# Attention on one core: q.k matmuls of two key steps together, then the value matmuls of two

### What does this kernel compute?

```python
# T = 2048, C = 512, N = 16 heads, K = 4 key/value heads, G = 4, H = 32
q = rms_norm(jnp.dot(x, q_kernel)); k = rms_norm(jnp.dot(x, k_kernel)); v = jnp.dot(x, v_kernel)
# rotary embedding on q and k
logits = jnp.einsum('btkgh,bskh->bkgts', q * scale, k)
probs = jax.nn.softmax(logits.astype(jnp.float32), axis=-1)
encoded = jnp.einsum('bkgts,bskh->btkgh', probs, v)
return jnp.dot(encoded.reshape(B, T, N * H), out_kernel)
```

### What was edited?

TensorE's order in the loop over n. Both halves of a step's q.k matmuls now stand together. The value matmuls come at odd n, for steps n - 3 and n - 2, behind the q.k matmuls of n. The ones-matmuls of a quad come at n % 4 = 2, between the q.k matmuls of step n and those of n + 1, one step earlier than before. ScalarE copies the finished value sums out of PSUM behind the exps of s = 1, not s = 0.

```diff
@@ scalar
-                        if s == 0:
+                        if s == 1:
                             if g:
                                 save_pv(b, g - 1)
@@ tensor
                         logits(b, n, 0)
-                        if n >= 2:
-                            values(b, n - 2)
-                        else:
-                            with pe.If(b > 0):
-                                values(b - 1, N + n - 2)
-                        if n % QUAD == QUAD - 1:
+                        logits(b, n, 1)
+                        if n % QUAD == QUAD - 2:
                             i = n // QUAD - 1
                             if i >= 0:
                                 denominators(b, i)
                             else:
                                 with pe.If(b > 0):
                                     denominators(b - 1, QUADS - 1)
-                        logits(b, n, 1)
+                        if n % 2:
+                            for m in (n - 3, n - 2):
+                                if m >= 0:
+                                    values(b, m)
+                                else:
+                                    with pe.If(b > 0):
+                                        values(b - 1, N + m)
```

### What did one profiled run look like?

The page is one execution under the profiler, slowest core; times in us unless marked ns, Lnnn a source line. Parts: engine busy times, 40 slices in busy tenths (PEclk is TensorE's granted clock), DMA queues, the critical chain, the costliest instruction groups (busy, mean ns, idle before and its releaser), DMA issues. The chain is left out here.

```text
span 1916.6 us, 26922 instructions
## 1 busy us (share of the span) xinstructions
PE 1767.2 (92%) x9080; PEld 1133.6 (59%) x9080; DVE 1269.9 (66%) x1652; ACT 995.4 (52%) x1351; POOL 380.3 (20%) x282
## 2 busy tenths in 40 slices
PE   6869999999999999889999768999999999799998
PEld 5753333433433443378888546776766767588886
DVE  6968997788688678734433488767687687343443
ACT  4548886788688678453222264454354443342221
POOL 5522000000000000063101244304224133350110
PEclk9979999999999999999999879999999999899999
DMA  3462221211211131062011230000000100421110
GB/s 101 115 180 73 90 89 24 69 43 24 66 23 24 23 83 29 22 201 97 1 66 66 95 99 12 23 33 11 28 27 22 44 0 27 154 83 66 66 44 23
DMA packets 64198, 113.17 MB, mean 59 GB/s; under 512 B 5088, under 2 KB 21600, under 8 KB 63968
## 3 DMA queue, kind: packets, MB, share of 16 engines
q1 hardware_dynamic: 64096, 111.82, 19.0%
HBM read 86.64 MB, written 25.17 MB: 58 GB/s over the span
## 5 line engine op out<-in xcount | busy, mean ns | idle before, releaser
L604 ACT ACTIVATE at_probs<-at_slot 128x1024 f32<-128x1024 f32 x512 | 495.2, 1028 | 131.8 <-PE at_slot L747 126.7
L747 PE MATMUL at_slot<-q_stack,k_stack 128*128 128x512 f32 x1024 | 313.6, 425 | 10.5 <-DVE at_ones L629 6.1
L747 PEld LDWEIGHTS at_slot<-q_stack,k_stack 128*128 128x128 f32 x1024 | 171.4, 189 | 252.6 <-ACT at_probs L604 210.1
L644 DVE TENSOR_TENSOR at_sums<-at_sums,at_probs 128x2048 f32<-128x2048 f32 x128 | 295.0, 2305 | 27.3 <-ACT at_probs L604 24.9
L1109 PE MATMUL f_gu_ps<-f_u_hi,f_gu_hi 128*128 128x512 f32 x704 | 280.0, 398 | 9.1 <-issue 6.6
L1109 PE MATMUL f_gu_ps<-f_u_lo,f_gu_hi 128*128 128x512 f32 x704 | 279.8, 397 | 0.0
L758 PE MATMUL at_pv<-at_probs,v_all 128*32 128x512 f32 x2048 | 272.8, 605 | 0.1
L1048 DVE SCALAR_TENSOR_TENSOR f_h<-f_gu_ps,f_scale,f_act_g 128x512 f32<-128x512 f32 x88 | 66.0, 750 | 205.1 <-ACT f_act_g L996 204.9
L644 DVE TENSOR_TENSOR at_sums<-at_probs 128x2048 f32<-128x2048 f32 x64 | 146.3, 2286 | 78.1 <-ACT at_probs L604 78.0
L996 ACT ACTIVATE f_act_g<-f_gu_ps,f_scale 128x512 f32<-128x512 f32 x88 | 60.5, 688 | 208.2 <-PE f_gu_ps L1109 207.9
L1109 PEld LDWEIGHTS f_gu_ps<-f_u_hi,f_gu_hi 128*128 128x128 f32 x704 | 133.3, 189 | 43.0 <-issue 11.2
(11 more groups left out here) (216 smaller groups left out, 3003.7 us busy)
## 6 DMA issues: line engine op xcount, KB each, us to landing
q_stack<-q_turned SPq DMA_DIRECT2D x64, 256.0 KB, 6.2
f_stage<-w_ffn SPq DMA_DIRECT2D x22, 512.0 KB, 3.7
at_w_seen<-w_ffn SPq DMA_DIRECT2D x11, 768.0 KB, 8.3
f_stage<-w_ffn SPq DMA_DIRECT2D x22, 256.0 KB, 4.0
qkv_x<-x SPq DMA_DIRECT2D x16, 256.0 KB, 3.2
q_turned<-qkv_q_hi SPq DMA_DIRECT2D x16, 256.0 KB, 2.3
q_turned<-qkv_q_lo SPq DMA_DIRECT2D x16, 256.0 KB, 3.1
at_y<-x SPq DMA_DIRECT2D x4, 1024.0 KB, 6.3
```

What stands on the lines that cost most here:

```text
L604: act.activation(wide, slots[i % 3][:, :, :].rearrange("p h t -> p (h t)"), ACT.Exp, scale=SCALE).then_inc(exp_done, 1)
L644: dve.tensor_tensor(acc[:, :], first, probs[:, n % RING, :], ALU.add).then_inc(dve_added, 1)
L747: last = pe.matmul(slots[i % 3][:, h, :], k_stack[:, g, s * P:(s + 1) * P], q_stack[g % 2][:, 2 * half + h, :], start=True, stop=True)
```

### How long did it take before?

| | before |
|---|---|
| median of 3 runs | 1920.12 us |
| profiled execution, its own time | 1918.32 us |
| its span in the profile | 1916.6 us |
| PE busy | 1767.2 us (92%) |
| ACT busy | 995.4 us (52%) |
| DVE busy | 1269.9 us (66%) |
| mean granted TensorE clock | 0.974 of full speed |
| q.k matmuls, L747 | 1024, busy 313.6 us |
| value matmuls, L758 | 2048, busy 272.8 us |
| exps, L604 | 512, busy 495.2 us, idle before them 131.8 us, of that 126.7 behind PE L747 |
| stretch 360 to 510 us, in the attention | PE busy 146.77 of 150 us, ACT 116.38, DVE 118.96, clock 1.00 |

### What was expected?

TensorE was taken to set the pace: a quad of 9.64 us against 9.36 adds 18 us over 64 quads, less about 3 us for pairs with an output projection, giving 1935 us, range 1914 to 1946.

### What happened to the run time?

The edit cost 1.1% of the run time.

The changed kernel takes 1943.68 us (median of 6 runs, 1936.57 to 1948.65) against 1921.97 us before in the same comparison: ratio 1.0106, 95% interval 1.0083 to 1.013, so 21.7 us slower. The profiled execution took 1947.76 us, its span is 1946.1 us, 29.5 us longer than that of before.

A forecast was written before the change was run, and what follows sets the result against it.

The forecast's parts named there:

- What bounds the loop: Attention's steady loop: TensorE sets the pace at 2.12 us a key step; ScalarE's two exps take 1.94 and idle 0.18.
- The saved turns between full-width and 32-column matmuls: TensorE's switches between q.k and value or ones-matmuls: three a quad instead of four, 0.32 us fewer.
- The slot wait: Eight q.k matmuls fill four halves with three slots; the fourth waits until 1.98 us, making the quad 9.64 against 9.36.
- the pairs with a projection inside: Some pairs of steps with an output projection between their halves escape the wait, for about 3 us.
- Additions and saving of the value sums keep slack: VectorE's additions and the saving of value sums in the attention loop were claimed to keep slack; no size given.
- The strongest other side, ScalarE frees slots in time: Attention loop: no slot wait, only turns count, 20 us less, 1900 us; faster by over 0.5% was given 0.14.

### Why was the prediction right, and where it was short?

**Main cause.** The changed order is 21.7 us slower (1.0106) because TensorE, which set the pace of the attention before with hardly a wait, now waits for two things: for a PSUM slot in a run of eight q.k matmuls (20.9 us in 60 places against 4.4 in 5), and for VectorE's reciprocal before the first ones-matmuls of 15 of the 16 head groups (7.7 us against 2.7, with stretches at half clock behind the longest). A quad, four key steps, has one pair of steps with ones-matmuls between its q.k matmuls and one plain pair, whose eight q.k matmuls come in a row. Four kernels with both causes, one or none show it; "split" below puts one value set between the two steps of the plain pair, "late" moves the first ones-matmuls of each head group back to their old place, and the last column runs from the first to the last weight load of the q.k matmuls in the trace:

| run of eight q.k matmuls | first ones-matmuls of a group | time against before | loop in the trace |
|---|---|---|---|
| yes | early, the change | 1.0106 (1.0083 to 1.013) | 670.7 us |
| no | early, split | 1.0075 (1.0057 to 1.0093) | 666.0 us |
| yes | late | 1.0055 (1.0036 to 1.0073) | 661.3 us |
| no | late, and split | 0.9995 (0.9976 to 1.0015) | 649.4 us |
| no | the kernel before | 1 | 650.0 us |

Moving the first ones-matmuls back saves 0.51% (about 10 us; 9.4 in the traces), and splitting the run of eight after that 0.60% (about 11.5 us; 11.9 in the traces). Each of these differences is uncertain by about 0.3 points. The two are not independent: the split alone saves 0.31% (4.7 us in the traces), because the wait for the reciprocal then grows from 7.7 to 14.0 us. ScalarE's later copy of the value sums stands in all four kernels, also in the one that ties with the kernel before, so it has no cost that can be seen; it was not tested by itself.

**What bounds the loop: right.** The forecast said that TensorE sets the pace and ScalarE has a little slack. With exps over 256 of their 1024 columns the old order kept its quad of 9.36 us and its total (0.9997).

**The saved turns between full-width and 32-column matmuls: right.** Forecast 0.32 us a quad; with the short exps, where no slot wait is left, the quad went from 9.36 to 9.01 us, and the new order was 16 us faster than the old. The Trainium skill, page "TensorEngine Tiling (Array Packing)", section "Key Properties", says that a change of tiling mode drains TensorE. The trace has a price at each such turn, about 0.20 us to the 32-column matmuls (1.12 us less four q.k matmuls of 0.23) and 0.12 back (1.00 us less a value set of 0.88); whether it is a drain it does not show.

**The slot wait: right in kind, and exact in the steady loop.** The forecast held that the fourth half of a run of eight waits for the exp of the first half until 1.98 us after the run's start: 4.52 us for the plain pair, 5.12 for the other, 9.64 for the quad. The trace has 1.99, then 4.51, 5.12 and 9.63. That the 1.98 came out so exactly was luck, for two terms in it were off and cancel: the first exp starts 0.91 to 0.93 us after the run's first matmul, not 0.76, and the waiting matmuls start about 0.05 us after the exp's end, not 0.2. The 0.76 was read from the exp of a step's second half, and the changed order begins its runs with a first half. The 0.2 was read at 292.77 us, where TensorE goes from one block of queries to the next, not in the steady loop. Summed over the kernel the forecast was 18 us less 3 for the pairs with a projection inside, 15 us; removing the wait alone, with the other cause gone, gave 11.5.

**The term that was missing: VectorE's reciprocal.** "Additions and saving of the value sums keep slack" weighed VectorE's additions and ScalarE's copy, and left out that the first ones-matmuls of a group also wait for the reciprocal (3.35 us on VectorE) that reads their PSUM bank. The change brings them a step forward; the term was put at zero and measured about 10 us. With these ones-matmuls moved back, 7.7 us of waiting for the reciprocal went and 2.3 us of waiting for VectorE's additions came, 5.4 us less. Most of the rest is clock: the granted clock fell to half in four short stretches of the loop with the change, in two with the ones-matmuls moved back, and in one before. Such a stretch cost about 1.6 us at 197 us (5.55 us from the ones-matmuls to the run after the next value matmuls, against 3.99 at 421 us), so two of them make about 3 us by estimate. In the split kernel with early ones-matmuls there were five, with late ones one, and the two loops are 16.6 us apart: 9.5 us of waits and, by the same estimate, 6 us of clock. By the 15 us that were forecast the time was to be 1935; with the missing term it came to 1943.68, inside the range of 1914 to 1946.

**The strongest other side, ScalarE frees slots in time: wrong here, true with short exps.** Putting all ones-matmuls back beside the value matmuls, which gives each quad two runs of eight and so two waits, took 1951.52 us (1.0153): its waits for a slot doubled, from 20.9 to 41.2 us.

**Open.** Where TensorE goes from one block of queries to the next, the changed order takes 4.82 us from its value matmuls to the next q.k matmuls (302.23 to 307.05) where 1.85 is usual, and the kernel before takes 2.02 us between two halves (290.75 to 292.77) where 0.46 is usual: 1.4 us more, three times. Most of that stays in the kernel that ties with the one before (4.55 us at the same place), and so do 4.5 us of waiting for VectorE's additions. Against them stand there the 2.7 us for the reciprocal and 1.2 us of the wait before the output projection (4.8 us in the loop against 6.0). That is not all of it: something small is saved elsewhere, and none of these was tested by itself.

### What carries over to other kernels?

Before grouping work on the engine that sets the pace, count the buffers between it and its consumer: a run longer than the buffers waits for the consumer's whole latency, even where the consumer has slack on average. Moving an operation earlier tightens every wait it carries, not only that for its input but also that for the last reader of its output buffer; list them all. When one wait is removed and the gain is small, look whether another wait of the same engine grew.

### What did the runs show of the hardware beyond expectation?

- A wait of TensorE can cost more than its length. After 1.75 us of waiting, to 197.19 us, the granted clock was 1.00 at first and fell during the next q.k matmuls; it was 0.50 in each window of 1 us from 199 to 201 us and 1.00 again at 202 us. In between, four q.k matmuls took 1.83 us and not 1.20, two value sets 2.87 and not 1.92. A wait of 0.88 us at the same place before the change left the clock at 1.00. But length does not decide it: in the kernel before, TensorE waits 2.00 us before the output projection three times, at 320, 485 and 650 us, and the clock stayed at 1.00 behind the first two and was 0.66 from 650 to 655 us behind the third. The Trainium skill, page "TensorE: Matmul & The Clock Gate", section "What's actually happening", has two levels, 1.2 and 2.4 GHz; the granted 0.50 and 1.00 agree with them.
- The exp of a step's second half starts 0.76 us after the half's first q.k matmul, that of its first half 0.91 to 0.93 us after it. The old order with short exps, where ScalarE is idle before each, has both in one run; the second exp's matmuls start 0.46 us after the first's, so it comes 0.92 us after them:

```profile
412.79 1.19 PE L748 MATMUL at_slot<-q_stack,k_stack 128*128 128x512 f32 x4
413.55 0.39 ACT L604 ACTIVATE at_probs<-at_slot 128x256 f32<-128x256 f32 x1 [1.13 <-PE at_slot L748]
...
414.17 0.39 ACT L604 ACTIVATE at_probs<-at_slot 128x256 f32<-128x256 f32 x1 [0.23 <-PE at_slot L748]
```

  The program has two more waits in front of a first half's exp (for the value matmuls and the additions of four steps before). That they make the 0.16 us is likely and was not tested.
- The part of the program behind the attention, the same code in all kernels, took 1128.7 to 1139.2 us from the last q.k weight load to the end of the span over the eight profiles (1128.9 before, 1136.3 after the change), so a single profile's span says little about a difference of 10 us.
